# Unread matmuls in TensorE's long waits, and the router's matmuls moved behind the shared expert's first projection

### What does this kernel compute?

```python
def xattn(Q, K, V):                       # Q = layernorm(x), K = V = ctx, 16 heads of 32
    q, k, v = heads(Q @ Wq + bq), heads(K @ Wk + bk), heads(V @ Wv + bv)
    A = softmax(einsum('blhe,bshe->bhls', q, k) / sqrt(32))
    return einsum('bhls,bshd->blhd', A, v).reshape(1, 512, 512) @ We + be

def attn(x):                              # x = layernorm(x)
    xn = x / max(norm(x), 1e-12) * sqrt(512) * gamma
    q, kv, a = split(xn @ W_qkva.T, 3)
    y = scan of y[t] = sigmoid(a[t]) * y[t-1] + kv[t] along the tokens
    return q * y

def ffn(x):                               # x = layernorm(x)
    W = top 4 of softmax(x @ gate_w.T), normalised, 0 elsewhere
    routed = sum over e of W[:, e] * (silu(x @ w1[e].T) @ w2[e].T)
    gate, up = split(x @ shared_gu.T, 2)
    return routed + (silu(gate) * up) @ shared_down.T

x = x + xattn(layernorm(x), ctx); x = x + attn(layernorm(x)); x = x + ffn(layernorm(x))
```

### Which lines change?

A helper `keep_running` issues matmuls of 512 columns whose results nobody reads. They are put at seven places: 20 ahead of stage 1's transposes, 24 at the end of stage 1, 30 at the beginning of stage 2 and 2 behind each of the 27 items of its prologue, 7, 7, 7 and 4 ahead of the four contraction tiles of the output projection's first token tile, 36 at the beginning of stage 3 and 28 ahead of the transposes of the norm before the experts. The operands are tiles that already lie in SBUF, and the bank is one that holds nothing at the time. Besides, the router's matmuls stand behind the shared gate projection (SG) instead of ahead of it, in bank 7 instead of bank 4, and the semaphore counts follow.

```diff
@@ -285,6 +285,14 @@
                     ins = eng.transpose(psum[:, k, t * P:(t + 1) * P], XN[:, t, k * P:(k + 1) * P], ident[:, :])
                     if t == TT - 1:
                         ins.then_inc(pe_tr, 1)
+
+        def keep_running(eng, n, bank, left, right):
+
+            for _ in range(n):
+                eng.matmul(psum[:, bank, :], left, right, start=True, stop=True)
+
+        def with_we(eng, n, bank):
+            keep_running(eng, n, bank, AH[:, 0, 0:P], AL[:, 0, :])
 
         def product3(eng, bank_ap, lh, ll, rh, rl, m=None, ready=None):
 
@@ -516,6 +524,10 @@
                 eng.wait_ge(dve_cl, 1)
                 keys(1, 1)
 
+                def with_wk(n):
+                    keep_running(eng, n, FIRST, wh[:, WK, 0, 0:P], wh[:, WK, 0, :])
+
+                with_wk(20)
                 eng.wait_ge(s_ident, 2)
                 eng.wait_ge(act_kh, 2 * KT)
                 eng.wait_ge(dve_kl, 2 * KT)
@@ -537,6 +549,8 @@
                 with eng.Fori(3, NCH // 2) as i:
                     chunk(i, 0)
                     chunk(i, 1)
+                eng.wait_ge(first_taken, 4 * (NCH - 4))
+                with_wk(24)
 
             @block.vector
             def _(eng):
@@ -890,10 +904,12 @@
                         else:
                             item(e, i, u)
 
+                with_we(eng, 30, 0)
                 for e in prologue():
                     if e[2:] == ("max", 1, NCH - 2, 0):
                         eng.wait_ge(s_kq[0][QUARTERS - 1], 48)
                     item(e, -1, 1)
+                    with_we(eng, 2, 0)
                 eng.wait_ge(const_c, 8)
                 step(0, 0)
                 step(0, 1)
@@ -906,6 +922,8 @@
                 def project(t, width_tiles):
 
                     for k in width_tiles:
+                        if t == 0:
+                            with_we(eng, 7 if k < KT - 1 else 4, RING[2])
                         eng.wait_ge(x_hi, k + 1)
                         eng.wait_ge(x_lo, k + 1)
                         for n, (left, right) in enumerate(((xh, AH), (xh, AL), (xl, AH))):
@@ -1089,7 +1107,7 @@
 
 
             OUT_WE, OUT_A, OUT_KV, OUT_Q = TT, 2 * TT, 3 * TT, 4 * TT
-            OUT_LOG, OUT_G, OUT_U, OUT_D = 4 * TT + 1, 5 * TT + 1, 6 * TT + 1, 7 * TT + 1
+            OUT_G, OUT_LOG, OUT_U, OUT_D = 5 * TT, 5 * TT + 1, 6 * TT + 1, 7 * TT + 1
             last_use = (OUT_A, OUT_KV, OUT_Q, OUT_G, OUT_U, OUT_D)
 
             block = ctx.enter_context(nc.Block())
@@ -1173,7 +1191,7 @@
                 eng.activation(pe[:, :, :], pr[:, :, :], ACT.Exp).then_inc(act_pe, 1)
                 preload(eng, ACT.Silu)
                 for m in range(KT):
-                    eng.wait_ge(pe_out, OUT_LOG + m + 1)
+                    eng.wait_ge(pe_out, OUT_Q + m + 1)
                     eng.activation(gate[:, m, :], psum[:, m, :], ACT.Silu).then_inc(act_sg, 1)
                 for m in range(KT):
                     eng.wait_ge(dve_gu, m + 1)
@@ -1220,6 +1238,7 @@
                     return bh[slot(n)], bl[slot(n)]
 
 
+                with_we(eng, 36, 7)
                 transpose_pe(eng, TT)
                 for b, n in ((0, WA), (KT, WKV), (0, WQ)):
                     h_, l_ = weights(n)
@@ -1237,20 +1256,23 @@
                         if k == KT - 1:
                             ins.then_inc(pe_tr, 1)
 
+                with_we(eng, 28, 0)
                 transpose_pe(eng, 2 * TT)
+                h_, l_ = weights(SG)
+                for m in range(KT):
+                    product3(eng, psum[:, m, :], h_, l_, AH, AL, slice(m * P, (m + 1) * P),
+                             ready=(act_hi, dve_lo, 2 * KT) if m == 0 else None).then_inc(pe_out, 1)
                 eng.wait_ge(act_gh, 1)
                 eng.wait_ge(dve_gl, 1)
                 for t in range(TT):
-                    ins = product3(eng, psum[:, 4, t * NEXP:(t + 1) * NEXP], AH, AL, gh, gl, slice(t * P, (t + 1) * P),
-                                   ready=(act_hi, dve_lo, 2 * KT))
+                    ins = product3(eng, psum[:, 7, t * NEXP:(t + 1) * NEXP], AH, AL, gh, gl, slice(t * P, (t + 1) * P))
                 ins.then_inc(pe_out, 1)
-                for b, n in ((0, SG), (KT, SU)):
-                    h_, l_ = weights(n)
-                    if n == SU:
+                h_, l_ = weights(SU)
+                for m in range(KT):
+                    if m == KT - 1:
                         eng.wait_ge(dve_logits, 1)
-                    for m in range(KT):
-                        product3(eng, psum[:, b + m, :], h_, l_, AH, AL, slice(m * P, (m + 1) * P))\
-                            .then_inc(pe_out, 1)
+                    product3(eng, psum[:, KT + m, :], h_, l_, AH, AL, slice(m * P, (m + 1) * P)).then_inc(pe_out, 1)
+
                 def first(e, u):
 
                     if isinstance(e, int) and e == 0:
@@ -1349,14 +1371,14 @@
                     return ap.unsqueeze(2).to_broadcast([P, TT, NEXP])
 
 
-                logits = psum[:, 4, 0:TT * NEXP].rearrange("p (t e) -> p t e", e=NEXP)
+                logits = psum[:, 7, 0:TT * NEXP].rearrange("p (t e) -> p t e", e=NEXP)
                 eng.wait_ge(pe_out, OUT_LOG)
                 link(eng, eng.tensor_reduce(r1[:, :], logits, AX.X, ALU.max))
                 eng.tensor_tensor(pr[:, :, :], logits, over_experts(r1[:, :]), ALU.subtract).then_inc(dve_logits, 1)
 
                 for m in range(KT):
                     eng.wait_ge(act_sg, m + 1)
-                    eng.wait_ge(pe_out, OUT_G + m + 1)
+                    eng.wait_ge(pe_out, OUT_LOG + m + 1)
                     eng.tensor_tensor(y[:, m, :], gate[:, m, :], psum[:, KT + m, :], ALU.mult).then_inc(dve_gu, 1)
                 for m in range(KT):
                     eng.wait_ge(act_hs, m + 1)
```

### Where does the old version spend its time?

How to read it: one execution, slowest core, us unless ns; L and a number is a source line. 1 busy time by engine, 2 the same in 40 slices (tenths; PEclk the granted TensorE clock), 3 DMA queues, 4 the chain that set the end, 5 groups by cost and what they waited for, 6 DMA issues and landing times. The chain is left out here.

```text
span 1812.6 us, 25778 instructions
## 1 busy us (share of the span) xinstructions
PE 1737.1 (96%) x8624; PEld 1133.6 (63%) x8624; DVE 1037.1 (57%) x1514; ACT 776.1 (43%) x852; POOL 982.4 (54%) x385
## 2 busy tenths in 40 slices
PE   7899999979999999999999999999848999999999
PEld 6788888855555555555555555554236888888887
DVE  5434444528777777777777777777964262222222
ACT  4122222203555655556555565556613333333331
POOL 3000000116889888898888888888935054444441
PEclk9999999987999999999999999999979899999999
DMA  8476665558342432423323333322023032223210
GB/s 267 148 233 192 192 192 192 170 159 197 83 107 59 103 95 67 107 65 100 90 77 96 79 86 90 90 80 76 24 71 117 23 116 94 96 100 103 93 69 24
DMA packets 106720, 200.40 MB, mean 111 GB/s; under 512 B 9472, under 2 KB 42240, under 8 KB 98480
## 3 DMA queue, kind: packets, MB, share of 16 engines
q1 hardware_dynamic: 55328, 146.08, 28.4%
q10 hardware_dynamic: 50976, 52.43, 8.6%
q0 software_dynamic: 368, 1.25, 0.2%
HBM read 142.32 MB, written 57.41 MB: 110 GB/s over the span
## 5 line engine op out<-in xcount | busy, mean ns | idle before, releaser
L760 POOL TENSOR_TENSOR pool_sum<-pool_sum,prob 128x1024 f32<-128x1024 f32 x304 | 729.1, 2399 | 60.3 <-ACT prob L794 34.1
L950 DVE TENSOR_REDUCE mx<-psum 128x1 f32<-128x512 f32 x976 | 610.2, 684 | 196.4 <-PE psum L851 194.2
L794 ACT ACTIVATE prob<-psum 128x1024 f32<-128x1024 f32 x512 | 504.3, 1023 | 342.9 <-PE psum L882 333.0
L851 PE MATMUL psum<-ks,qmax 96*128 96x512 f32 x976 | 380.9, 441 | 15.2 <-DMA ks<-kl_scratch 13.5
L863 PE MATMUL psum<-prob,vh 128*32 128x512 f32 x2048 | 335.8, 599 | 0.9 <-ACT prob L794 0.9
L882 PE MATMUL psum<-qexp,ks 98*128 98x512 f32 x1024 | 325.5, 401 | 7.8 <-ACT prob L794 7.8
L863 PE MATMUL psum<-prob,ones 128*32 128x512 f32 x704 | 332.6, 598 | 0.0
L851 PEld LDWEIGHTS psum<-ks,qmax 96*128 96x128 f32 x976 | 186.1, 191 | 225.4 <-issue 137.4
L1109 POOL TENSOR_TENSOR bl<-raw,bh 128x2048 fp32r<-128x2048 f32 x38 | 175.2, 4613 | 268.4 <-ACT bh L1105 268.4
L882 PEld LDWEIGHTS psum<-qexp,ks 98*128 98x128 f32 x1024 | 185.8, 190 | 52.8 <-ACT prob L794 18.6
L863 PEld LDWEIGHTS psum<-prob,vh 128*32 128x32 f32 x2048 | 77.1, 109 | 174.9 <-issue 127.0
(11 more groups left out here) (153 smaller groups left out, 1985.6 us busy)
## 6 DMA issues: line engine op xcount, KB each, us to landing
ks<-kh_scratch SPq DMA_DIRECT2D x128, 256.0 KB, 4.1
kh_scratch<-khi ACTq DMA_DIRECT2D x16, 1024.0 KB, 4.2
kl_scratch<-klo ACTq DMA_DIRECT2D x16, 1024.0 KB, 6.3
v_scratch<-vsb ACTq DMA_DIRECT2D x16, 1024.0 KB, 5.1
ks<-kl_scratch SPq DMA_DIRECT2D x64, 256.0 KB, 4.7
vh<-v_scratch SPq DMA_DIRECT2D x16, 1024.0 KB, 4.9
raw<-w1T_dram SPq DMA_DIRECT2D x16, 1024.0 KB, 5.3
raw<-w2T_dram SPq DMA_DIRECT2D x16, 1024.0 KB, 5.3
```

The source lines that it names most:

```text
L760: eng.tensor_tensor(pool_sum[u][:, :, :], so_far, pair, ALU.add).then_inc(pool_added, 1)
L794: eng.activation(prob[:, at:at + 2, :], psum[:, 2 * b:2 * b + 2, :], ACT.Exp)\
L851: ins = eng.matmul(psum[:, bank, :], qmax[n][0:3 * E, qt * P:(qt + 1) * P], ks[n][0:3 * E, kc * CH:(kc + 1) * CH], start=True, stop=True)
L950: ins = eng.tensor_reduce(mx[:, qt, kc:kc + 1], psum[:, RING[at[2]], :], AX.X, ALU.max)
```

### How fast was the old version?

| What | Before |
| --- | --- |
| median of 3 runs, lowest | 1815.7 us, 1814.1 us |
| profiled execution, its own time | 1814.43 us |
| its span | 1812.6 us |
| TensorE busy | 1737.1 us, 96% |
| mean granted TensorE clock | 0.975 |
| TensorE's longest waits: first keys of stage 2 on a load | 13.5 us |
| transposes of stage 3's first norm on VectorE | 16.7 us in 3 waits, the longest 10.1 us |
| transposes of the norm ahead of the experts on VectorE | 7.4 us |
| transposes of stage 1's norm on VectorE | 5.3 us |
| output projection of stage 2 on VectorE | 6.5 us in 4 waits |
| granted clock 405:425 us, 1320:1325, 1345:1365, 1415:1420 | 0.50, 0.53, 0.50, 0.50 |
| TensorE busy in 1425:1600 us | all of it |

### What was predicted before the run?

TensorE was taken to bound nearly the whole kernel, its clock standing at half after each long wait. The terms were summed to 10 us of 1815.7; the forecast was 1805 us, between 1797 and 1812.

### Faster or slower?

Change in run time: -0.38%.

The changed kernel took 1807.66 us (median of 6 runs, 1806.89 to 1809.9) against 1815.63 us before. The ratio of the two is 0.9962 with a 95% interval of 0.9948 to 0.9977: 4.2 to 9.4 us faster. Two of the six executions before took 2153.53 and 3415.34 us, far from the other four, whose median is 1814.8 us, and the ratio leaves them out. The profiled execution took 1808.82 us, its span is 1806.9 us, and the mean granted clock rose from 0.975 to 0.992.

The account below looks back on a forecast made before the run.

Parts of the forecast that it names:

- stage 1 and the output projection: Stage 1: faster transposes and four slow matmuls behind them give about 2.5 us; output projection: slow matmuls give about 1.5 us.
- stage 2's prologue gives nothing: Stage 2's prologue: 27 items lose some 1.6 us, which faster first scores about give back: zero.
- the 36 at the beginning of stage 3: Stage 3's beginning: normalised tiles come one by one, so the clock falls again despite 36 matmuls: 0.5 us.
- the step ahead of the experts: Ahead of the experts: transposes 0.9 us, SG 2, router 3.5, about 1 lost again ahead of SU: 5.5 us.
- The step that failed: Router ahead of the experts: standing behind warm SG, it gives 3.5 us of its 8.85 us, mostly at half clock.
- The feared case: Stage 2's prologue: unread matmuls at half clock, 1.26 us per item instead of 0.60; 27 items lose 18 us: 1824 us.

### Why was the prediction right on the time, and where its largest term was wrong?

**The main cause.** The time went from 1815.6 to 1807.7 us for two reasons, worth 3 to 4.5 us each. The first is 45 of the 217 unread matmuls: with 20 ahead of stage 1's transposes and 25 in the output projection alone the kernel took 1812.3 us, 3.1 us less than the kernel before (ratio 0.9985, 0.9975 to 0.9994). The second is the router's place: with its matmuls behind SG, the shared gate projection, and no unread matmul anywhere it took 1811.1 us, 4.2 less (ratio 0.9977, 0.9967 to 0.9987). With both it took 1807.85 us, the time of the whole change. The medians in us:

| Unread matmuls | router ahead of SG | router behind SG |
| --- | --- | --- |
| none | 1815.38 | 1811.14 |
| 45 at two places | 1812.30 | 1807.85 |
| all 217 | 1810.98 | 1807.66 |

The kernel before took 1814.95 us beside the 1807.85, 1815.63 beside the 1807.66, and 1815.38 beside the other three. The move is worth 3.3 to 4.5 us in each row, the 45 unread matmuls 3.1 to 3.3 in each column. The 172 others make 1.3 and 0.2 us, and the runs of these pairs overlap (1810.25 to 1812.96 against 1808.93 to 1812.80 with the router ahead), so a gain from them is not shown.

**Right: stage 1 and the output projection.** I expected 2.5 us from faster transposes and four slow matmuls behind them in stage 1, and 1.5 us in the output projection. The traces of before and after show 2.45 and 1.38 us, and all eight traces bear it out: stage 1 from its transposes on took 343.36 to 344.81 us in the three without these unread matmuls and 342.05 to 342.12 in the five with them, the way through the output projection 24.52 to 24.67 and 22.65 to 23.15. In both places the unread matmuls end just before the wait does (0.72 us ahead of stage 1's transposes, 0.2 to 0.4 in the projection), and TensorE's own work comes next on the path without another wait. In the output projection the granted clock in 1320 to 1325 us went from 0.53 to 1.00.

**Right: stage 2's prologue gives nothing.** The two unread matmuls per item made TensorE slower than VectorE, whose 16 maxima went from 9.66 to 11.21 us; the 27 items lost 1.77 us (1.6 expected), and the first scores at full clock gave back 1.32. That 1.6 was met is partly luck: an item took 0.71 us and not the 0.66 of the sum, so the first 16 maxima alone lost 1.55 us, while the eight matmuls of the negated maxima ran at full clock and took 1.06 us instead of 1.92. Without the unread matmuls the stretch from the first item to the first weighted sum took 26.23 to 27.00 us in five traces, with them 26.65 to 26.72 in three.

**Right: the 36 at the beginning of stage 3 do next to nothing.** I expected 0.5 us, since VectorE hands over the normalised tiles one by one and the clock falls again in between. So it was: TensorE waited 4.0 and 3.5 us for the last two tiles. The granted clock from 1345 to 1360 us was 0.58 after (0.50 before), and the recurrence's products began at half clock as before. The 0.92 us that these products were shorter is within what varies without the 36: their time was 35.19 to 36.48 us in three traces with the 36, and 35.11 to 36.38 in five without.

**Wrong: the step ahead of the experts, 5.5 us, the largest term.** The traces of before and after show 2.1 us from the transposes ahead of the experts to the last accumulation (403.72 to 401.62). Its parts:

- The transposes gave 1.34 us (0.9 expected), and SG at full clock 2.06 (13.37 to 11.31 us; 2 expected).
- The router was to give 3.5 us because a warm SG stood ahead of it. It gave 0.85: 8.85 us before, 8.00 after, with 21 matmuls of 48 at 0.11 us in both. So the clock gave nothing here. The 0.85 are waits: before, the router's first matmuls waited three times for the next tile of AL, the low part of the normalised tokens, 0.38 us from one matmul to the next instead of 0.11, and behind SG all tiles are there.
- SU, the shared up projection, was to lose 1 us, if the clock fell ahead of it. It lost 2.1 (11.25 to 13.38 us): the first ten of its matmuls were slow, as SG's had been.

The step that failed is that full clock ahead of the router keeps it there. The kernel before already spoke against it. Its router, too, began at full clock, with 21 matmuls 0.11 us apart but for the waits, and the clock fell inside it, so its slow half was not what was left of the wait ahead of the transposes (busy time by stretch, then two rows of the timeline at a wait for AL):

```profile
1410.00:1415.00 5.00, 4.34 (x29) 4.19 (x29) 1.93 (x4) 2.36 (x4) 0.00 (x0) 0.84 0.00 0
1415.00:1420.00 5.00, 5.00 (x23) 4.90 (x23) 0.45 (x2) 0.16 (x1) 0.00 (x0) 0.50 0.00 0
...
1410.49 0.26 PE L298 MATMUL psum<-gh,AL 128*128 128x16 f32 x1
1410.88 0.25 PE L298 MATMUL psum<-gh,AH 128*128 128x16 f32 x1
```

After the change a run of 48 matmuls 16 columns wide lets the clock fall while TensorE never stops: busy in all of 1415 to 1425 us, granted clock 0.89 and then 0.50. The Trainium skill (TensorE: Matmul & The Clock Gate, section "HAM oscillation — how this bites in real kernels") describes the fall of the clock for gaps in which TensorE idles; the fall behind the other waits agrees with that (0.63 mean from 395 to 400 us behind stage 1's end, before the change, with no matmul in it), and the router's differs from it, since there is no gap. In this pair of traces the move therefore, but for the waits, only shifted the slow stretch from the router and SG to the router and SU. That the narrow run is the cause, and not the cost of the narrow matmuls themselves, was shown by putting each of them behind a wide matmul of SG, with all unread matmuls kept: all 48 then cost 0.11 us, the granted clock stayed at 1.00, nothing behind them was slow, and the kernel took 1803.85 us, 3.8 us less than with the change.

**My first correction was wrong too.** From the two traces I then held the move to be worth under 1 us and expected 1808.5 us for the unread matmuls alone; it was 1810.98. One trace is one draw. With the router ahead of SG 21, 12, 7 and 6 of its 48 matmuls were fast in four traces, behind SG 37, 47 and 21 in three, and the times from the transposes to the end average 404.2 and 400.9 us. So the move's 3.3 us are two things: some 0.8 us of waits for AL, and on average 23 more fast matmuls, each 0.10 us shorter. Why more of them are fast behind SG the runs do not show. The trace of before had the most fast matmuls of its order and that of the change the fewest of its own, so their pair understated the move; the change is also the only one of the three behind SG with the 28 unread matmuls ahead of the transposes, so how much of that was chance stays open. The same page of the Trainium skill (section "What's actually happening") warns that the number of slow matmuls until the clock rises differs between runs of one kernel. Here it is the number of fast ones until it falls, and it differs in the same way: 21 and 12 in two kernels whose code is the same in this stretch, 37 and 47 in two others.

**The 28 ahead of the experts' transposes.** They shorten the way to the first product from 4.50 or 4.54 to 3.20 us in every trace, but with the router right behind them the total was 403.80 and 403.75 us, between the 403.72 and 405.34 without them: the router lost what the transposes won (6 and 7 fast matmuls). With the router behind SG, 401.62 us with them stands against 401.28 and 399.72 without. Whether they do harm there or that is chance stays open; these traces show no gain from them.

**The sum.** 10 us were forecast, and 7 to 8 measured. (The terms ahead of the experts make 5.4 and not 5.5, and 1815.7 less 10 is 1805.7, not 1805; neither matters.) By the traces of before and after the stretch of the experts was 3.4 us too high, and the others came about as said. The feared case, unread matmuls at half clock in the prologue, did not come: from 400 to 435 us the granted clock was 1.00.

### What carries over to other kernels?

Filling a wait pays only where the slow work right behind it lies on the path and has no other wait: here 45 unread matmuls at two places brought 3.1 to 3.3 us, 172 others nothing that is clear of the scatter, and where another engine hands over tiles one by one, or sets the rate, they brought nothing clear or took back what they gave (1.77 us lost and 1.32 gained in the prologue). Look for slow stretches in which TensorE is busy, too: a run of narrow matmuls took 8.0 us here and made the next product 2.1 us longer, and spreading it between wide ones left 5.1 us and took another 3.8 us off the changed kernel. And where two traces differ by one or two microseconds around a rise or fall of the clock, take several traces before one of them becomes a cause.

### What did the runs show of the hardware?

- The granted clock fell in a run of narrow matmuls with no idle time. In the changed kernel the 48 matmuls of 16 columns came 0.11 us apart at 1.00 and 0.21 us apart at 0.50, and the first ten wide matmuls behind them 0.43 us apart instead of 0.23.
- One by one between wide matmuls the narrow ones stayed at 0.11 us, and the clock at 1.00 (one trace).
- The point of the fall varied between traces of the same order: after 6 to 21 of the 48 matmuls with the router ahead of SG, after 21 to 47 behind it. Where the code of this stretch was the same it was 21 and 12, 7 and 6, 37 and 47.
- Slow transposes were enough to bring the clock up: with no unread matmul ahead of them, SG behind them began at full clock (48 matmuls in 11.3 us).
